# The 64x64 products of an attention stage gathered into two groups per quad on TensorE

## The chip, the cores and the metric

The kernel runs on one core of a Trainium2 chip, in one launch. The metric is device time in microseconds (us), of one execution from start to end; lower is better.

## What is computed

The reference is a block of a network on 128 sequences of 64 rows and 1024 columns. Cut to what matters here (float32 throughout, b over the sequences):

```
mixed = einsum('boi,bih->boh', agg_w, x) + agg_b        # 64x64 matrix per sequence, from cond
qkv   = mixed @ w_qkv.T + b_qkv                         # 1024 -> 3 * 512
scores = einsum('bhfc,bhtc->bhft', k, q), causal        # 8 heads of 64
vals  = einsum('bhft,bhfc->bhtc', softmax(scores, over f), v)
x = x + vals @ w_o.T + b_o
x = x + scale * (conv1d(x) + ctx + bias) @ (2 * kernel - 1)
```

`agg_w` and `agg_b` come from a small network on the condition vectors; the convolution has 9 taps and 4 groups over the 64 rows.

## The kernel before

The work is written by hand, each engine with its own list of instructions and semaphores between them. A setup turns and splits the weights; then `attend` does mixing, q/k/v and attention for all sequences, and `feed_forward` does the rest. The change lies in `attend` alone.

Two sequences make a pair (128 rows: one sequence on the lower 64 partitions, one on the upper), two pairs a quad; there are 32 quads. Full products of q, k and v are split into high and low parts, three matmuls for one. TensorE's list for one step q:

- `qk_part(q, 0..3)`: four parts of the transposed q and k of quad q, each 48 full matmuls of 128x256, into banks 0, 1, 0, 1 of `qkv_ps`
- `v_part(q, 0)` and `v_part(q, 1)`, called v0 and v1 below: V of each pair, 24 full matmuls of 128x512, into banks 0 and 1 of `qkv_ps`
- three kinds of corner product, 64x64 on a quarter of the array: `score` and `values` of the two pairs of quad q-1, and `mix_x` of the two pairs of quad q+1 (the first and the second mixing). A mixing is 32 instructions, both pairs' scores 32, a pair's values 16; each leaves two records in the trace, so the rows show 64, 64 and 32.

A part may begin only when the part two before it has been copied out of its bank: `bank_ready(q, i)` waits `qkv_out >= 6 * q + i - 1`. The counter `qkv_out` is raised by VectorE, in order, by `qk_part_out(q, 0..3)` (copies into `qk_t`) and `v_out` (copies into `v_sb`). For v0 (i = 4) the wait is thus for the copy of part 2.

VectorE's list for a step: copy of part 0; softmax of quad q-1's first pair, its normalising and its turn (`turn_probs`); copy of part 1; `add_bias` of the first mixing; cut, maximum and sum of the second pair's softmax; copy of part 2; normalising; copy of part 3; turn; `add_bias` of the second mixing; `v_out` of both pairs. In each softmax VectorE waits for GpSimd (`add_masked`) and for ScalarE (`exponent`). GpSimd takes, in this order, the first pair's `add_masked`, the first mixing's `low_part`, the second pair's `add_masked`, the second mixing's `low_part`. ScalarE takes the exponents, the `high_part` of the mixings, and `values_out`, which copies the values out of `vals_ps`.

The mixing's result goes through `add_bias` (VectorE), `high_part` (ScalarE) and `low_part` (GpSimd, counter `y_low`); `qk_part(q, 0)` waits for all of the quad's low parts: `pe.wait_ge(y_low, 4 * (q + 1))`.

In the step behind the last quad (q = 32) the last values are interleaved with `turn_wo`, which turns the output weights for `feed_forward`.

Of the kernel before, what the change touches and what calls it, by code (L numbers as in the profile page):

```python
# [36 lines left out]
def live(t, steps=PAIRS):  # L37

    return not isinstance(t, int) or 0 <= t < steps
# [8 lines left out]
def pair(q, e):  # L48

    return 2 * q + e, q, e  # L50
# [120 lines left out]
def attend(nc, x_rows, cond, fside, w0, b0, w1, b1, w2, b2, experts, bias_k, ctx_w, w_qkv, b_qkv,  # L171
# [8 lines left out]
    with ExitStack() as ctx:  # L180
# [95 lines left out]
        with nc.Block() as block:  # L276
# [153 lines left out]
            def _(act):  # L430
# [24 lines left out]
                                             ACT.Copy).then_inc(wt_hi, 1)  # L455

                def values_out(t, r, c):
                    act.wait_ge(vals_acc, t + 1)
                    if live(t - 2):
                        act.wait_ge(vals_stored[c], 16 * r)  # L460
                    for b in range(2):
                        rows = slice(SEQ * b, SEQ * b + SEQ)
                        nc.scalar.activation(vals[:, c, :, rows],
                                             vals_ps[b][:, c * HP * SEQ:(c + 1) * HP * SEQ].rearrange("p (a n) -> p a n", a=HP),
                                             ACT.Copy).then_inc(vals_out, 1)
# [54 lines left out]
            def _(dve):  # L520
# [88 lines left out]
                def v_out(t, q, e):  # L609
                    dve.wait_ge(qkv_acc, 6 * q + 4 + e + 1)  # L610
                    if live(t - 2):
                        dve.wait_ge(vals_acc, t - 1)
                    nc.vector.tensor_tensor(v_sb[:, e, :], qkv_ps[e][:, :], v_bias[:, :], ALU.add).then_inc(qkv_out, 1)
# [41 lines left out]
                def turn_probs(t, r, c):  # L655

                    dve.wait_ge(probs_ready, t + 1)
                    if live(t - 2):
                        dve.wait_ge(vals_acc, t - 1)
                    for b in range(2):  # L660
                        for i in range(2):
                            for j in range(2):
                                here, there = SEQ * b + TURN * i, SEQ * b + TURN * j
                                last = nc.vector.transpose(probs_t[there:there + TURN, c, :, TURN * i:TURN * (i + 1)],  # L664
                                                           probs[here:here + TURN, :, TURN * j:TURN * (j + 1)])
                    last.then_inc(probs_turned, 1)
# [11 lines left out]
                def step(r, c):  # L678
                    q = at(r, c, 0)[0]
                    if live(q, QUADS):  # L680
                        qk_part_out(q, 0)
                    if live(q - 1, QUADS):
                        softmax(*pair(q - 1, 0))
                        normalise(*pair(q - 1, 0))
                        turn_probs(*pair(q - 1, 0))
                    if live(q, QUADS):
                        qk_part_out(q, 1)
                    if live(q + 1, QUADS):
                        add_bias(*pair(q + 1, 0))
                    if live(q - 1, QUADS):  # L690
                        softmax(*pair(q - 1, 1))
                    if live(q, QUADS):
                        qk_part_out(q, 2)
                    if live(q - 1, QUADS):
                        normalise(*pair(q - 1, 1))
                    if live(q, QUADS):
                        qk_part_out(q, 3)
                    if live(q - 1, QUADS):
                        turn_probs(*pair(q - 1, 1))
                    if live(q + 1, QUADS):  # L700
                        add_bias(*pair(q + 1, 1))
                    if live(q, QUADS):
                        v_out(*pair(q, 0))
                        v_out(*pair(q, 1))

                run_setup(gate, tile_low, step)
# [14 lines left out]
            def _(pe):  # L721
# [90 lines left out]
                def v_part(q, e, slot):  # L812
                    bank_ready(q, 4 + e)
                    n = 0
                    for h in range(HC):
                        for y, w in ((y_hi, w_hi), (y_hi, w_lo), (y_lo, w_hi)):
                            last = pe.matmul(qkv_ps[e][:, :], y[:, slot, h, e * P:(e + 1) * P], w[:, h, 2 * PART:3 * PART],  # L817
                                             start=(n == 0), stop=(n == 3 * HC - 1))
                            n += 1
                    last.then_inc(qkv_acc, 1)  # L820
# [15 lines left out]

                def values(t, r, c):
                    pe.wait_ge(probs_turned, t + 1)
                    if live(t - 1):
                        pe.wait_ge(vals_out, 2 * t)  # L840
                    pe.nop(nofuse=True)
                    for a in range(HP):
                        for parity in range(2):
                            head = 2 * a + parity
                            for b in range(2):
                                rows = slice(SEQ * b, SEQ * b + SEQ)
                                last = pe.matmul(vals_ps[b][HEAD * parity:HEAD * parity + HEAD, (c * HP + a) * SEQ:(c * HP + a + 1) * SEQ],
                                                 v_sb[rows, c, head * HEAD:(head + 1) * HEAD], probs_t[rows, c, HP * parity + a, :],
                                                 start=True, stop=True)
                    last.then_inc(vals_acc, 1)  # L850
# [25 lines left out]
                def step(r, c):  # L876
                    q, _, slot = at(r, c, 0)
                    if live(q, QUADS):
                        qk_part(q, 0, slot)
                    if live(q - 1, QUADS):  # L880
                        score(*pair(q - 1, 0))
                        score(*pair(q - 1, 1))
                    if isinstance(q, int) and q == QUADS:
                        turn_wo(0, 1, 2, 3)
                    if live(q, QUADS):
                        qk_part(q, 1, slot)
                    if live(q + 1, QUADS):
                        mix_x(*pair(q + 1, 0))
                    if live(q, QUADS):
                        qk_part(q, 2, slot)  # L890
                    if live(q, QUADS):
                        qk_part(q, 3, slot)
                    if live(q - 1, QUADS):
                        values(*pair(q - 1, 0))
                    if isinstance(q, int) and q == QUADS:
                        turn_wo(4, 5)
                    if live(q + 1, QUADS):
                        mix_x(*pair(q + 1, 1))
                    if live(q, QUADS):
                        v_part(q, 0, slot)  # L900
                    if live(q - 1, QUADS):
                        values(*pair(q - 1, 1))
                    if live(q, QUADS):
                        v_part(q, 1, slot)

# [335 lines left out]
```

## Time and profile before

| what | us |
|---|---|
| median of 3 runs | 2355.19 (2355.14 to 2357.5) |
| the profiled execution | 2355.66 |
| its span, first to last instruction | 2353.9 |
| TensorE busy in the span | 2298.1 (98%) |
| VectorE / ScalarE / GpSimd busy | 1365.3 / 367.8 / 608.6 |

The span is the time from the first to the last instruction of the profiled execution. TensorE is by far the busiest engine; its matmuls overlap in the records (each row shows longer than the distance to the next), so what a piece of its work costs is read from starts, not from durations.

### The profile page before, as it was taken

The numbers are of one execution on the slowest core, as the hardware profiler recorded it, in microseconds if no ns is written. First come the engines' busy times: TensorE is split into PE (matmuls) and PEld (weight loads), VectorE is DVE, ScalarE is ACT, GpSimd is POOL, SyncE is SP. The second block draws the span as 40 slices with busy tenths as digits, with TensorE's granted clock in tenths as the row PEclk, the third lists the DMA queues.
The fourth block names the chain that finished last, engine by engine and source line by source line (L and its number), as shares of the span: only waits on it lengthen the run. The fifth ranks groups of instructions, "written<-read, shape, count | busy, mean of one in ns | idle before, by whom it ended". The sixth has DMA issues, their size and how long they took to land. (4 is left out here: it accounts for less than half of the span.)

```text
span 2353.9 us, 52891 instructions
## 1 busy us (share of the span) xinstructions
PE 2298.1 (98%) x21158; PEld 2034.5 (86%) x21158; DVE 1365.3 (58%) x1982; ACT 367.8 (16%) x620; POOL 608.6 (26%) x405
## 2 busy tenths in 40 slices
PE   6999999999999999999999699999999999999998
PEld 5999898989898989898989488888888888888887
DVE  4345454545454545454546667667766667666664
ACT  3011111111111111111111121111111111111111
POOL 1112121212121212121211233333333333333333
PEclk9999999999999999999999799999999999999999
DMA  6311111111111111111110276555555555555553
GB/s 211 100 48 45 49 47 47 43 51 43 52 43 51 43 52 43 51 43 51 43 51 15 72 211 197 187 182 191 192 190 178 192 192 191 180 191 190 191 184 114
DMA packets 173532, 261.58 MB, mean 111 GB/s; under 512 B 29557, under 2 KB 112501, under 8 KB 173173
## 3 DMA queue, kind: packets, MB, share of 16 engines
q1 hardware_dynamic: 173372, 259.06, 33.8%
q8 instruction: 148, 2.42, 0.4%
q14 instruction: 12, 0.09, 0.0%
HBM read 172.74 MB, written 86.25 MB: 110 GB/s over the span
## 5 line engine op out<-in xcount | busy, mean ns | idle before, releaser
L807 PE MATMUL qkv_ps<-y_hi,w_hi 128*128 128x256 f32 x2048 | 580.0, 283 | 8.5 <-issue 4.7
L807 PE MATMUL qkv_ps<-y_lo,w_hi 128*128 128x256 f32 x2048 | 572.8, 280 | 0.0
L807 PE MATMUL qkv_ps<-y_hi,w_lo 128*128 128x256 f32 x2048 | 571.4, 279 | 0.0
L807 PEld LDWEIGHTS qkv_ps<-y_hi,w_hi 128*128 128x128 f32 x2048 | 384.8, 188 | 19.3 <-issue 9.2
L1201 PE MATMUL ffn_ps<-signs,conv_lo 128*128 128x512 f32 x1024 | 401.4, 392 | 0.0
L1201 PE MATMUL ffn_ps<-signs,conv_hi 128*128 128x512 f32 x1024 | 401.3, 392 | 0.0
L807 PEld LDWEIGHTS qkv_ps<-y_lo,w_hi 128*128 128x128 f32 x2048 | 385.0, 188 | 0.8
L807 PEld LDWEIGHTS qkv_ps<-y_hi,w_lo 128*128 128x128 f32 x2048 | 385.0, 188 | 0.0
L1043 POOL TENSOR_TENSOR win_lo<-win,win_hi 128x1032 fp32r<-128x1032 f32 x64 | 170.1, 2658 | 635.0 <-ACT win_hi L1068 635.0
L413 POOL TENSOR_TENSOR y_lo<-y_sum,y_hi 128x512 fp32r<-128x512 f32 x128 | 162.5, 1291 | 652.5 <-ACT y_hi L479 652.5
L1143 DVE SCALAR_TENSOR_TENSOR result<-ffn_ps,scale_sb,x_res 128x512 f32<-128x512 f32 x128 | 147.3, 1150 | 155.6 <-PE ffn_ps L1201 155.6
L664 DVE STREAM_TRANSPOSE probs_t<-probs 32x256 f32<-32x256 f32 x512 | 223.1, 436 | 8.5
L1201 PEld LDWEIGHTS ffn_ps<-signs,conv_hi 128*128 128x128 f32 x1024 | 192.6, 188 | 40.0
L1201 PEld LDWEIGHTS ffn_ps<-signs,conv_lo 128*128 128x128 f32 x1024 | 192.4, 188 | 40.1
L604 DVE TENSOR_TENSOR qk_t<-qkv_ps,qk_bias 128x512 f32<-128x512 f32 x128 | 88.1, 688 | 219.4 <-PE score_ps L833 199.1
L1172 PE MATMUL out_ps<-wo_hi,vals_hi 128*128 128x512 f32 x512 | 201.3, 393 | 8.8 <-DVE x L1112 5.7
L817 PE MATMUL qkv_ps<-w_hi,y_hi 128*128 128x512 f32 x512 | 209.1, 408 | 0.5
L817 PE MATMUL qkv_ps<-w_hi,y_lo 128*128 128x512 f32 x512 | 202.5, 395 | 0.0
L817 PE MATMUL qkv_ps<-w_lo,y_hi 128*128 128x512 f32 x512 | 202.3, 395 | 0.0
L1172 PE MATMUL out_ps<-wo_lo,vals_hi 128*128 128x512 f32 x512 | 200.9, 392 | 0.0
L1172 PE MATMUL out_ps<-wo_hi,vals_lo 128*128 128x512 f32 x512 | 200.6, 392 | 0.0
L1112 DVE TENSOR_TENSOR x<-out_ps,x_res 128x512 f32<-128x512 f32 x128 | 145.1, 1136 | 93.5 <-PE out_ps L1172 93.5
(132 smaller groups left out, 3125.3 us busy)
## 6 DMA issues: line engine op xcount, KB each, us to landing
x_sb<-in_x_dram SPq DMA_DIRECT2D x64, 512.0 KB, 3.1
x_res<-in_x_dram SPq DMA_DIRECT2D x64, 512.0 KB, 4.2
x_d<-x SPq DMA_DIRECT2D x64, 512.0 KB, 3.0
win<-x_d SPq DMA_DIRECT2D x512, 64.0 KB, 2.9
x_res<-x_d SPq DMA_DIRECT2D x64, 512.0 KB, 5.2
out_dram<-result SPq DMA_DIRECT2D x64, 512.0 KB, 3.0
vals_d<-vals SPq DMA_DIRECT2D x64, 256.0 KB, 2.7
vals_in<-vals_d SPq DMA_DIRECT2D x64, 256.0 KB, 3.2
```

Of the source, the lines that this page charges most:

```text
L413: nc.gpsimd.tensor_tensor(y_lo[:, slot, :, cols], y_sum[:, :, rows], y_hi[:, slot, :, cols].bitcast(F32), ALU.subtract).then_inc(y_low, 1)
L604: nc.vector.tensor_tensor(qk_t[:, 2 * i:2 * i + 2, :], qkv_ps[i % 2][:, :].rearrange("p (a n) -> p a n", a=2), qk_bias[:, 2 * i:2 * i + 2] ...
L664: last = nc.vector.transpose(probs_t[there:there + TURN, c, :, TURN * i:TURN * (i + 1)], probs[here:here + TURN, :, TURN * j:TURN * (j + 1)])
L807: last = pe.matmul(qkv_ps[i % 2][:, half * 2 * P:(half + 1) * 2 * P], w[:, h, cols], y[:, slot, h, :], start=(n == 0), stop=(n == 3 * HC - 1))
L817: last = pe.matmul(qkv_ps[e][:, :], y[:, slot, h, e * P:(e + 1) * P], w[:, h, 2 * PART:3 * PART], start=(n == 0), stop=(n == 3 * HC - 1))
L1043: nc.gpsimd.tensor_tensor(win_lo[:, c].rearrange("p b g j -> p (b g) j"), win[:, c], win_hi[:, c].rearrange("p b g j -> p (b g) j").bitcas ...
L1112: nc.vector.tensor_tensor(x1[:, c, part, :], out_ps[b][:, :].rearrange("p (q j) -> p q j", j=NJ), x_phases[:, part, :], ALU.add).then_inc( ...
L1143: nc.vector.scalar_tensor_tensor(out=result[:, c, cols].rearrange("p (j q) -> p j q", q=PH), in0=ffn_ps[b][:, :].rearrange("p (j q) -> p j ...
L1172: last = pe.matmul(out_ps[b][:, :], v[:, c, a, :], w[:, a, b * BANK:(b + 1) * BANK], start=(n == 0), stop=(n == 3 * HP - 1))
L1201: last = pe.matmul(ffn_ps[b][:, :], m[:, c, p].rearrange("p g o -> p (g o)"), signs[:, p, b * BANK:(b + 1) * BANK], start=(n == 0), stop=( ...
```

## The change

The four kinds of step keep their instructions; their order on TensorE changes, and what has to follow on VectorE and ScalarE. On TensorE the first mixing moves from behind part 1 to directly behind the scores; v0 moves ahead of the values; the values of both pairs and the second mixing stand together between v0 and v1. Only the first pair's values wait for the copies of the quad before. On VectorE the copy of v0 moves ahead of the second mixing's bias add. On ScalarE the copy of the first pair's values waits until both pairs' products are done, since both lie in the same two banks.

```diff
                 def values_out(t, r, c):
-                    act.wait_ge(vals_acc, t + 1)
+
+                    act.wait_ge(vals_acc, 2 * (r + 1))
...
                     if live(q - 1, QUADS):
                         turn_probs(*pair(q - 1, 1))
+                    if live(q, QUADS):
+                        v_out(*pair(q, 0))
                     if live(q + 1, QUADS):
                         add_bias(*pair(q + 1, 1))
                     if live(q, QUADS):
-                        v_out(*pair(q, 0))
                         v_out(*pair(q, 1))
...
                 def values(t, r, c):
                     pe.wait_ge(probs_turned, t + 1)
-                    if live(t - 1):
+                    if c == 0 and live(t - 1):
                         pe.wait_ge(vals_out, 2 * t)
...
                         turn_wo(0, 1, 2, 3)
+                    if live(q + 1, QUADS):
+                        mix_x(*pair(q + 1, 0))
                     if live(q, QUADS):
                         qk_part(q, 1, slot)
-                    if live(q + 1, QUADS):
-                        mix_x(*pair(q + 1, 0))
                     if live(q, QUADS):
                         qk_part(q, 2, slot)
                     if live(q, QUADS):
                         qk_part(q, 3, slot)
+                    if live(q, QUADS):
+                        v_part(q, 0, slot)
                     if live(q - 1, QUADS):
                         values(*pair(q - 1, 0))
+                        values(*pair(q - 1, 1))
                     if isinstance(q, int) and q == QUADS:
                         turn_wo(4, 5)
                     if live(q + 1, QUADS):
                         mix_x(*pair(q + 1, 1))
-                    if live(q, QUADS):
-                        v_part(q, 0, slot)
-                    if live(q - 1, QUADS):
-                        values(*pair(q - 1, 1))
                     if live(q, QUADS):
                         v_part(q, 1, slot)
```

On TensorE, in the first quad of the loop, the place behind the scores reads thus before (`qkv_ps<-y_hi,w_hi 128x256` with a wait is the first matmul of a q/k part; the other matmuls of the part are left out; ISA and REGISTER_ALU rows are waits and the registers they need):

```order
L833 MATMUL score_ps<-qk_t 64x64 [waits qkv_out,scores_cut]
L833 MATMUL score_ps<-qk_t 64x64 x15
L807 MATMUL qkv_ps<-y_hi,w_hi 128x256 [waits qkv_out]
...
L776 ISA
L778 ISA [waits inputs_in0]
L784 MATMUL y_ps<-mix_sb,x_sb 64x64 [waits y_added]
L784 MATMUL y_ps<-mix_sb,x_sb 64x64 x31
```

And of the change, where lines of TensorE's list count two more:

```order
L835 MATMUL score_ps<-qk_t 64x64 [waits qkv_out,scores_cut]
L835 MATMUL score_ps<-qk_t 64x64 x15
L778 ISA
L780 ISA [waits inputs_in0]
L786 MATMUL y_ps<-mix_sb,x_sb 64x64 [waits y_added]
L786 MATMUL y_ps<-mix_sb,x_sb 64x64 x31
L809 MATMUL qkv_ps<-y_hi,w_hi 128x256 [waits qkv_out]
```

The first mixing (`y_ps`) has moved ahead of q/k part 1 and follows the scores with no full matmul between.

On TensorE, behind q/k part 3 of the same quad, before (`qkv_ps<-w_hi,y_hi 128x512` with a wait is the first matmul of a V part):

```order
L840 REGISTER_ALU [waits probs_turned]
L847 MATMUL vals_ps<-probs_t,v_sb 64x64 [waits vals_out]
L847 MATMUL vals_ps<-probs_t,v_sb 64x64 x15
L778 ISA [waits inputs_in1]
L784 MATMUL y_ps<-mix_sb,x_sb 64x64 [waits y_added]
L784 MATMUL y_ps<-mix_sb,x_sb 64x64 x31
L795 REGISTER_ALU
L817 MATMUL qkv_ps<-w_hi,y_hi 128x512 [waits qkv_out]
...
L847 MATMUL vals_ps<-probs_t,v_sb 64x64 [waits vals_out]
L847 MATMUL vals_ps<-probs_t,v_sb 64x64 x15
L795 REGISTER_ALU
L817 MATMUL qkv_ps<-w_hi,y_hi 128x512 [waits qkv_out]
```

And of the change:

```order
L797 REGISTER_ALU
L819 MATMUL qkv_ps<-w_hi,y_hi 128x512 [waits qkv_out]
...
L842 REGISTER_ALU [waits probs_turned]
L849 MATMUL vals_ps<-probs_t,v_sb 64x64 [waits vals_out]
L849 MATMUL vals_ps<-probs_t,v_sb 64x64 x15
L840 REGISTER_ALU
L849 MATMUL vals_ps<-probs_t,v_sb 64x64 [waits probs_turned]
L849 MATMUL vals_ps<-probs_t,v_sb 64x64 x15
L780 ISA [waits inputs_in1]
L786 MATMUL y_ps<-mix_sb,x_sb 64x64 [waits y_added]
L786 MATMUL y_ps<-mix_sb,x_sb 64x64 x31
L797 REGISTER_ALU
L819 MATMUL qkv_ps<-w_hi,y_hi 128x512 [waits qkv_out]
```

v0, with its wait on `qkv_out`, now comes directly behind q/k part 3, and the values of both pairs and the second mixing stand in one row behind it.

On VectorE, at the end of the same quad, behind the second pair's turn, of the change (`v_sb` are the copies of V, `y_sum` the bias add of the second mixing; before, both `v_sb` rows stood behind both `y_sum` rows):

```order
L665 STREAM_TRANSPOSE probs_t<-probs 32x8x32 x7
L611 REGISTER_ALU
L613 REGISTER_ALU [waits qkv_acc]
L614 TENSOR_TENSOR v_sb<-qkv_ps,v_bias 128x512 [waits vals_acc]
L672 ISA
L674 REGISTER_ALU [waits y_acc]
L675 TENSOR_TENSOR y_sum<-y_ps,aggb_sb 128x8x64 [waits y_low]
L672 REGISTER_ALU
L675 TENSOR_TENSOR y_sum<-y_ps,aggb_sb 128x8x64 [waits y_low,y_acc]
L611 REGISTER_ALU
L614 TENSOR_TENSOR v_sb<-qkv_ps,v_bias 128x512 [waits vals_acc,qkv_acc]
```

The copy of v0 stands ahead of the bias add, and nothing ahead of the turn has moved.

## Rows read from the trace of the kernel before

**Rows 1.** Stretches: length; busy of PE, PEld, DVE, ACT, POOL; PEclk, DMA.

```profile
130.00:1292.00 1162.00, 1154.19 (x14662) 1057.80 (x14662) 608.50 (x1186) 145.53 (x293) 223.72 (x176) 1.00 0.14 45
1310.70:1327.70 17.00, 6.10 (x80) 5.08 (x80) 14.33 (x30) 3.40 (x8) 1.62 (x2) 0.50 0.33 115
```

**Rows 2.** TensorE's timeline, scores: start, duration, records; last row: next quad's.

```profile
605.76 0.28 PE L807 MATMUL qkv_ps<-y_hi,w_lo 128*128 128x256 f32 x1
605.97 1.16 PE L833 MATMUL score_ps<-qk_t 64*64 64x64 f32 x64
607.06 0.38 PE L807 MATMUL qkv_ps<-y_hi,w_hi 128*128 128x256 f32 x1
607.28 0.28 PE L807 MATMUL qkv_ps<-y_lo,w_hi 128*128 128x256 f32 x1
...
612.70 0.28 PE L807 MATMUL qkv_ps<-y_hi,w_lo 128*128 128x256 f32 x1
...
645.98 0.39 PE L807 MATMUL qkv_ps<-y_hi,w_hi 128*128 128x256 f32 x1
```

**Rows 3.** TensorE's timeline, first values, second mixing, start of v0.

```profile
625.29 0.28 PE L807 MATMUL qkv_ps<-y_hi,w_lo 128*128 128x256 f32 x1
625.50 0.69 PE L847 MATMUL vals_ps<-probs_t,v_sb 64*64 64x64 f32 x32
626.01 1.11 PE L784 MATMUL y_ps<-mix_sb,x_sb 64*64 64x64 f32 x64
627.07 0.50 PE L817 MATMUL qkv_ps<-w_hi,y_hi 128*128 128x512 f32 x1
627.41 0.40 PE L817 MATMUL qkv_ps<-w_lo,y_hi 128*128 128x512 f32 x1
```

**Rows 4.** TensorE's timeline, end of v0, second values, start of v1.

```profile
632.54 0.40 PE L817 MATMUL qkv_ps<-w_hi,y_lo 128*128 128x512 f32 x1
632.87 0.69 PE L847 MATMUL vals_ps<-probs_t,v_sb 64*64 64x64 f32 x32
...
633.84 0.39 PE L817 MATMUL qkv_ps<-w_lo,y_hi 128*128 128x512 f32 x1
```

**Rows 5.** VectorE's timeline, same quad; in brackets idle time and releaser.

```profile
607.20 0.69 DVE L604 TENSOR_TENSOR qk_t<-qkv_ps,qk_bias 128x512 f32<-128x512 f32 x1 [6.41 <-PE score_ps L833]
...
617.46 0.69 DVE L604 TENSOR_TENSOR qk_t<-qkv_ps,qk_bias 128x512 f32<-128x512 f32 x1
...
623.33 0.69 DVE L637 TENSOR_REDUCE row_max<-scores 128x8 f32<-128x512 f32 x1 [3.32 <-POOL scores L405]
...
626.33 0.69 DVE L604 TENSOR_TENSOR qk_t<-qkv_ps,qk_bias 128x512 f32<-128x512 f32 x1
...
628.13 3.58 DVE L664 STREAM_TRANSPOSE probs_t<-probs 32x256 f32<-32x256 f32 x8
```

**Rows 6.** GpSimd's timeline, the first mixing's low parts in the same quad.

```profile
619.49 2.54 POOL L413 TENSOR_TENSOR y_lo<-y_sum,y_hi 128x512 fp32r<-128x512 f32 x2 [9.57 <-ACT y_hi L479]
```

**Rows 7.** VectorE's writes of qk_t, 140 to 1320: who waited (us, times).

```profile
  PEld qkv_ps L817: 1.7, 9
```

**Rows 8.** Timelines at start-up: a mixing, its bias add, its low parts.

```profile
43.11 1.99 PE L784 MATMUL y_ps<-mix_sb,x_sb 64*64 64x64 f32 x64 [4.53 <-DMA aggb_sb<-aggb_d]
45.14 1.29 DVE L674 TENSOR_TENSOR y_sum<-y_ps,aggb_sb 128x512 f32<-128x512 f32 x2 [4.88 <-PE y_ps L784]
46.58 2.50 POOL L413 TENSOR_TENSOR y_lo<-y_sum,y_hi 128x512 fp32r<-128x512 f32 x2 [44.64 <-ACT y_hi L479]
```

**Rows 9.** Timelines of quad 31: VectorE's copy of part 2, end of part 3.

```profile
1290.25 0.65 DVE L604 TENSOR_TENSOR qk_t<-qkv_ps,qk_bias 128x512 f32<-128x512 f32 x1
...
1290.97 0.28 PE L807 MATMUL qkv_ps<-y_hi,w_lo 128*128 128x256 f32 x1
```

**Rows 10.** Timelines at the end of the stage: the last values, copies of weights.

```profile
1319.69 1.08 ACT L484 ACTIVATE wo_hi<-qkv_ps 128x512 fp32r<-128x512 f32 x2
...
1324.70 1.13 PE L847 MATMUL vals_ps<-probs_t,v_sb 64*64 64x64 f32 x32 [6.28 <-DVE probs_t L664]
```

## Prediction

> **What bounds the kernel now.** I first read the table of busy time by stretch for the attention stage, where all edits lie: TensorE is busy 1154 of 1162 us at the full granted clock [rows 1], so what the stage costs is the length of TensorE's own sequence, and every new wait on it is paid in full. Then I read TensorE's timeline over one quad (four sequences) of the steady loop, from one end of the scores to the next, 607.06 to 645.98 us: 38.92 us [rows 2]. All the other quads with the full set of steps go by the same sequence. Two things are to be seen in it.
>
> First, each group of corner products (64x64, two records per product) costs more than its records. Between full matmuls the spacing is 0.118 us for the q and k parts (46 spacings from 607.28 to 612.70) [rows 2] and 0.233 us for the V parts (22 spacings from 627.41 to 632.54) [rows 3, 4]. From the last full matmul ahead of a group to the second one behind it, less two regular spacings, the cost is:
> - 64 records (scores): 607.28 - 605.76 - 2 x 0.118 = 1.28 us [rows 2]
> - 96 records (values and the second mixing): 627.41 - 625.29 - 0.118 - 0.233 = 1.77 us [rows 3]
> - 32 records (second pair's values): 633.84 - 632.54 - 2 x 0.233 = 0.83 us [rows 4]
>
> That is a line: 0.45 and 0.49 us for 32 records more, so 0.47 us (14.7 ns a record) and about 0.36 us for being a group at all. The quad has four groups: scores 64, first mixing 64 (whose neighbours on either side are the same full matmuls, so I price it as the scores), 96 and 32, together 5.16 us.
>
> Second, the first V group (v0) starts at 627.07 [rows 3], and VectorE ends its copy of q/k part 2 at 626.33 + 0.69 = 627.02 [rows 5]. They are the same event: v0 and part 2 share bank 0, and v0's wait on qkv_out asks for just that copy. In nine quads the trace even names it, as short waits of the V weight loads on the q/k copies [rows 7]. Today the corner work ahead of v0 fills TensorE's time until that copy is done, to within a few hundredths.
>
> Why the copy is so late: VectorE begins with part 0 behind the scores (607.20), works through the first pair's softmax, and reaches part 1 at 617.46. The second pair's masked scores come back from GpSimd only at 623.3 (VectorE sat idle 3.32 us for them) because GpSimd takes the low parts of the first mixing first, 619.49 to 622.03 [rows 6], and only then comes part 2 at 626.33 [rows 5]. It is one chain from the end of the scores, 19.96 us long, that does not depend on what TensorE does in the meantime as long as the first mixing and part 1 are in time.
>
> **The change, part by part.**
>
> First mixing right behind the scores: part 1 now comes about 1 us later, near 614.0 instead of 612.9, and VectorE wants it at 617.46 [rows 5]; the mixing is ready earlier than before, but VectorE's order still takes it behind part 1's copy. So the chain to part 2's copy keeps its 19.96 us: nothing there gets earlier. I take nothing for this edit in either direction.
>
> v0 ahead of the values: TensorE would now be ready for v0 at 627.07 - 1.28 - 1.77 + 0.94 (64 more records at 14.7 ns behind the scores) = 624.96 us, counted from the same end of the scores. Part 2's copy is still due at 627.02. So v0 waits 2.1 us and starts, as before, 0.05 us behind the copy. What the move saves ahead of v0 is all handed back as this wait. Term: 0.
>
> Behind v0: before, one group of 32 records, 0.83 us. Now 128 records (both pairs' values and the second mixing). By the line that is 1.77 + 0.47 = 2.24 us. Term: +1.41 us a quad. This is the corner work that used to be cover and now stands on the path. Bounds: with the smallest step per 32 records (0.45) it is 1.35 us; with the spacing of records inside the mixing, (627.07 - 626.01)/64 = 16.6 ns [rows 3], for all 96 it is 1.59 us. I take the line through three groups, as the nearest rows to a whole group.
>
> The second pair's values wait for its turned probabilities, ready at 628.13 + 3.6 = 631.7 [rows 5]; they now start near 627.07 + 5.7 + 0.5 = 633.3, so that wait costs nothing, with 1.6 us in hand. ScalarE's copies of the values now wait for both pairs, and behind the first stands its high part of the second mixing; but the products of both pairs end about 1 us before that mixing does, and two copies are short beside it. VectorE's copy of v0 ahead of the bias add runs in the same time.
>
> The second mixing is now nearer to the next quad's q/k part 0, which waits for its low part. At start-up, where nothing is in the way, that chain takes from the mixing's end at 45.10 to 49.08: 3.98 us (bias add, high part, low part) [rows 8]. v1 covers 24 x 0.233 = 5.6 us. It fits with 1.6 us to spare, so nothing.
>
> SyncE's loads of the next inputs wait on the bias adds, which move by at most some 3 us in a queue that has most of a quad in hand: nothing. The first quad has no scores or values, so its two mixings stay two single groups: nothing.
>
> Quad 31 has no mixing and VectorE's copy comes early enough: done at 1290.25 + 0.65 = 1290.90, with the last full matmul at 1290.97 [rows 9]. v0 can follow at once, and two groups of 32 become one of 64: 1.28 - 1.66 = -0.4 us.
>
> The tail: the turns of output weights 4 and 5 now stand behind the second pair's values (1324.70) instead of ahead, and ScalarE's two copies of them, 1.08 us, which began at 1319.69 before, come behind as well [rows 10]. Weights 6 and 7 and the bands follow those. From below 0 (hidden by the last store of values), from above 2.5 us (both copies, the two value copies and one subtraction in a row); I take +1.5 us, most of it being those 1.08 us.
>
> **The sum**, against the profiled execution's own 2355.66 us (span 2353.9): 30 quads have scores, values and mixings all together, 30 x 1.41 = 42.3; -0.4; +1.5: +43.4 us, so 2399.1. The profiled run is 0.5 us from the median, 2355.19, inside the spread of the runs. I forecast 2399 us. By the bounds, 30 x 1.35 - 0.4 + 0 = +40 and 30 x 1.59 - 0.4 + 2.5 = +50; with the wait's landing uncertain by 0.05 us a quad, 1.5 us either way: 2394 to 2407.
>
> **A rule that speaks for the change.** The rows show 0.36 us per group beyond its records. The Trainium skill, TensorEngine Tiling (Array Packing), under Key Properties, says that changing the tiling mode, not merely the tile, drains the engine; by that rule alone two drains fewer in each quad would give about 2336 us, the first rival below. The rows agree that an edge costs something. The same page, under PSUM Bottleneck, says that tiling hastens TensorE and not the emptying of PSUM; that is the side on which I come down, for the copy of part 2 is such an emptying.
>
> **The rivals.**
> - *The edges are saved and nothing waits (faster).* Four groups at 5.16 us become two of 128 records at 4.48: -0.68 a quad, 30 times -20.4, with the ends +1.1: 2336 us. For it: TensorE is the bound, and the edges are real. Against: the copy of part 2 would have to be done by 624.9 and is done at 627.02. It breaks even where that copy comes 1.4 us earlier. Chance 0.07.
> - *A partial shift, VectorE's chain being shorter by just about that much:* no change, 2355 to 2358. Nothing in the rows shortens it. Chance 0.03.
> - *The second mixing's chain comes too late for the next quad.* Putting VectorE's v0 copy (0.69) and the two value copies (0.66) into the 3.98 us still leaves 5.3 of 5.6 us. If it runs 0.7 us over, +21: 2420. Chance 0.06.
> - *The clock.* TensorE now idles 2.1 us in each quad beside 2 us of corner work. The granted clock was 1.00 throughout the stage and 0.50 where TensorE was busy only 6 of 17 us [rows 1]. If each idle stretch brought half rate for as long as itself, +1.05 x 30 = +32: 2431. With TensorE 95% busy I think it unlikely: 0.04.
>
> **How the numbers follow.** The forecast's mechanism has 0.80, and its own range is 2394 to 2407. I widen it to 2392 to 2411, for a chain of VectorE slightly shorter than now and for a mild form of the late mixing. A measurement of this kernel tells about 0.2% (5 us) from no change. Faster by more than that: the first rival and a little of the second, 0.08; within: 0.02; slower: 0.90.
>
> **What would show it.** In the profile after: corner rows of 128 records, two groups a quad; from the end of the scores' group (with the mixing's 1 us behind it) to v0 still 20.0 us; a wait of about 2 us ahead of v0, released by VectorE's copy into qk_t, some 30 times, 60 us in all, and TensorE's busy share in the stage down from 99% to about 95%; a quad of 40.3 us instead of 38.9. The next quad's part 0 should show no wait for y_lo, the second pair's values none for probs_t, and the clock should stay at 1.00. I am wrong if v0 starts well before 20.0 us behind the scores (then the chain had slack that I don't see), if a group of 128 records costs much other than 2.24 us, or if a second wait shows behind v1.

## The result and the profile after

The changed kernel takes 2408.2 us (median of 4 runs, 2407.15 to 2408.69); the kernel before took 2355.67 us on the same chip. The ratio is 1.0223 (95% interval 1.0208 to 1.0239): slower by 52.5 us, where 43 was forecast; 2408 lies inside the range given (2392 to 2411) and above the mechanism's own (2394 to 2407). The profiled execution took 2407.92 us, its span is 2406.2 us against 2353.9, a difference of 52.3.

The first line of the profile after, busy time by engine, and the stretch of the stage that answers to [rows 1]:

```profile
PE 2297.6 (95%) x21158; PEld 2040.8 (85%) x21158; DVE 1343.7 (56%) x1982; ACT 367.3 (15%) x620; POOL 607.1 (25%) x405
```

```profile
130.00:1340.00 1210.00, 1156.41 (x14634) 1066.06 (x14633) 607.11 (x1183) 144.13 (x292) 223.90 (x176) 0.98 0.13 43
```

TensorE is busy for 1156 of 1210 us, 95.6%, and idle for 53.6. Before it was busy 99%. The granted clock, the third number from the end, is no longer 1.00 but 0.98; this is not small print, as the next tables show.

TensorE's timeline over one quad of the changed kernel, from scores to scores, answers to [rows 2 to 4]:

```profile
586.45 0.28 PE L809 MATMUL qkv_ps<-y_hi,w_lo 128*128 128x256 f32 x1
586.66 1.16 PE L835 MATMUL score_ps<-qk_t 64*64 64x64 f32 x64
587.73 1.16 PE L786 MATMUL y_ps<-mix_sb,x_sb 64*64 64x64 f32 x64
588.82 0.38 PE L809 MATMUL qkv_ps<-y_hi,w_hi 128*128 128x256 f32 x1
...
605.61 0.27 PE L809 MATMUL qkv_ps<-y_hi,w_lo 128*128 128x256 f32 x1
607.75 0.50 PE L819 MATMUL qkv_ps<-w_hi,y_hi 128*128 128x512 f32 x1 [1.86 <-DVE qk_t L605]
...
613.22 0.40 PE L819 MATMUL qkv_ps<-w_hi,y_lo 128*128 128x512 f32 x1
613.54 1.16 PE L849 MATMUL vals_ps<-probs_t,v_sb 64*64 64x64 f32 x64
614.52 1.14 PE L786 MATMUL y_ps<-mix_sb,x_sb 64*64 64x64 f32 x64
615.60 0.50 PE L819 MATMUL qkv_ps<-w_hi,y_hi 128*128 128x512 f32 x1
615.93 0.40 PE L819 MATMUL qkv_ps<-w_lo,y_hi 128*128 128x512 f32 x1
...
626.99 1.16 PE L835 MATMUL score_ps<-qk_t 64*64 64x64 f32 x64
```

Two groups of 128 records stand where four groups stood. v0 begins at 607.75, 20.02 us behind the end of the scores (587.73); before it was 627.07 - 607.06 = 20.01 [rows 2, 3]. In front of it TensorE is idle for 1.86 us, and the bracket names VectorE's write of qk_t. The quad is 626.99 - 586.66 = 40.33 us long. VectorE's timeline of the same quad answers to [rows 5]:

```profile
587.96 0.69 DVE L605 TENSOR_TENSOR qk_t<-qkv_ps,qk_bias 128x512 f32<-128x512 f32 x1 [6.11 <-PE score_ps L835]
...
604.01 0.69 DVE L638 TENSOR_REDUCE row_max<-scores 128x8 f32<-128x512 f32 x1 [3.31 <-POOL scores L405]
...
607.00 0.69 DVE L605 TENSOR_TENSOR qk_t<-qkv_ps,qk_bias 128x512 f32<-128x512 f32 x1
```

The copy of part 2 ends at 607.69 and v0 follows 0.06 us later: one event, as before. GpSimd's low parts of the first mixing, still ahead of the second pair's masked scores, answer to [rows 6]:

```profile
600.18 2.54 POOL L413 TENSOR_TENSOR y_lo<-y_sum,y_hi 128x512 fp32r<-128x512 f32 x2 [9.48 <-ACT y_hi L480]
602.68 1.29 POOL L405 TENSOR_TENSOR scores<-scores,masked 128x512 f32<-128x512 f32 x1
```

The waits of TensorE in the stage (total, times, longest) answer to [rows 7]:

```profile
PE qkv_ps L819 <- DVE qk_t L605: 53.6, 29, 1.9
```

So far all is as forecast. What was not forecast is in the table by stretch, here the first of eleven stretches and the sum of all (the columns are those of [rows 1]):

```profile
239.00:242.40 3.40, 3.40 (x10) 2.65 (x9) 3.32 (x8) 0.00 (x0) 0.00 (x0) 0.50 0.00 0
...
sum 37.40, PE 37.40 PEld 29.08 DVE 36.49 ACT 0.00 POOL 0.00; mean PE 3.40 PEld 2.64 DVE 3.32 ACT 0.00 POOL 0.00
```

In eleven of the quads TensorE runs for 3.4 us at a granted clock of 0.50, which is the lower of its two levels (1.2 GHz). One of them on the timeline:

```profile
565.91 0.50 PE L819 MATMUL qkv_ps<-w_hi,y_hi 128*128 128x512 f32 x1 [1.91 <-DVE qk_t L605]
566.48 0.41 PE L819 MATMUL qkv_ps<-w_hi,y_lo 128*128 128x512 f32 x1
...
567.12 0.63 PE L819 MATMUL qkv_ps<-w_lo,y_hi 128*128 128x512 f32 x1
567.54 0.63 PE L819 MATMUL qkv_ps<-w_hi,y_lo 128*128 128x512 f32 x1
...
570.35 0.39 PE L819 MATMUL qkv_ps<-w_hi,y_hi 128*128 128x512 f32 x1
```

After the idle 1.91 us, v0 begins at its normal pace; from 567.12 the starts are 0.42 us apart instead of 0.233, until 570.35. v0's 24 starts take 7.01 us there and 5.47 elsewhere. A quad with such a stretch lasts 41.83 to 41.95 us, the others 40.24 to 40.33, but for three of 40.43 to 40.59: 1.55 us each, 17.1 us in all. The 29 waits are 1.69 to 1.93 us long. The lower clock follows eleven of the eighteen that last 1.89 us or longer, and none of the eleven shorter ones (1.69 to 1.88).

One part of the time fell. The steady loop does two quads in a pass, and at the end of each of 13 passes TensorE's sequencer jumps back. The jump, its count, least, median and longest time in ns and its first and last start (the 14th is the loop's exit), before:

```profile
L57 PEldq COMPARE_BRANCH  x14: 83/4607/4810, 202.2 to 1224.5; - x14
```

and after:

```profile
L57 PEldq COMPARE_BRANCH  x14: 76/3520/3865, 207.4 to 1273.3; - x14
```

Matmuls already in TensorE's queue cover most of this. Before, they ran out a little too early in each of the 13 passes. The first pass, before:

```profile
206.07 0.40 PE L817 MATMUL qkv_ps<-w_hi,y_lo 128*128 128x512 f32 x1
207.11 0.38 PE L807 MATMUL qkv_ps<-y_hi,w_hi 128*128 128x256 f32 x1 [0.65 <-issue]
```

By the starts of the matmuls these gaps were 0.28 to 1.00 us long, 9.4 us in all; after the change none is over 0.1 us.

From the scores of the first full quad to those thirty quads later the time is 1177.73 us before and 1226.99 after: +49.3. It is made of 30 x 1.385 = +41.5 (plain quads, that is, without such a stretch or gap), +17.1 (stretches at half rate) and -9.4 (gaps at the jump). The start of the stage gives +1.0 and its end with all that follows +2.1; the whole is 52.3. The +1.0 need not be the change's: in the eleven traces of this case the scores of the first full quad come anywhere from 94.3 to 97.8 us.

### The profile page after: what moved, and what is told of

Same layout as the page of the kernel before. It is cut to its first block and busy times, and to the rows that moved or that the text cites. A ratio compares the mean times of both kernels' runs of the same rounds, so it can differ in the third digit from the quotient of the medians.

```text
span 2406.2 us, 52877 instructions
## 1 busy us (share of the span) xinstructions
PE 2297.6 (95%) x21158; PEld 2040.8 (85%) x21158; DVE 1343.7 (56%) x1982; ACT 367.3 (15%) x620; POOL 607.1 (25%) x405
## 5 line engine op out<-in xcount | busy, mean ns | idle before, releaser
L819 PE MATMUL qkv_ps<-w_hi,y_hi 128*128 128x512 f32 x512 | 215.7, 421 | 54.8 <-DVE qk_t L605 54.8
L819 PE MATMUL qkv_ps<-w_lo,y_hi 128*128 128x512 f32 x512 | 209.5, 409 | 0.0
L819 PE MATMUL qkv_ps<-w_hi,y_lo 128*128 128x512 f32 x512 | 209.1, 408 | 0.0
```

## The experiments

The first four kernels ran on one chip, where the kernel before took 2355.19 us. The theory to test: v0 is tied to VectorE's copy of part 2, what is moved behind v0 is paid in full, and the wait that takes its place brings the lower clock as well. The rivals: TensorE's groups themselves cost the time, or the first mixing's new place does.

**The copy of part 2 earlier.** The changed kernel, with the copy placed right behind the cut of the second pair's scores, that is, ahead of VectorE's wait for GpSimd:

```diff
+                    if between is not None:
+                        between()
...
-                        softmax(*pair(q - 1, 1))
-                    if live(q, QUADS):
+                        softmax(*pair(q - 1, 1), (lambda: qk_part_out(q, 2)) if live(q, QUADS) else None)
+                    elif live(q, QUADS):
                         qk_part_out(q, 2)
```

> The changed kernel with VectorE's copy of q/k part 2 moved up, right behind the cut of the second pair's scores, where VectorE sat idle for 3.3 us. Theory 1 (the changed kernel loses by v0's wait on that copy): the wait ahead of v0 is gone, v0 starts near 17.9 us behind the scores instead of 20.0, a quad takes 38.2 us, the granted clock stays at 1.00 in the stage, and the time is about 2337 us, 20 us below the kernel before (some 9 us lower if the loop's gaps stay away as in the changed kernel). Rival (the corner products themselves got dearer by bunching): 2390 us or more, still slower than before. Rival (the second pair's values then wait for the turned probabilities, due at 24 to 24.6 us): up to 0.5 us a quad given back, 2350 us.

Measured: 2331.12 us (2329.66 to 2332.64), ratio 0.9896 (0.9881 to 0.9911). This version beats both kernels. VectorE's timeline of one quad, and below it TensorE's:

```profile
607.41 0.74 DVE L630 TENSOR_TENSOR scores<-score_ps,mask 128x256 f32<-128x256 f32 x2
608.07 0.68 DVE L605 TENSOR_TENSOR qk_t<-qkv_ps,qk_bias 128x512 f32<-128x512 f32 x1
...
611.46 0.69 DVE L640 TENSOR_REDUCE row_max<-scores 128x8 f32<-128x512 f32 x1 [2.71 <-POOL scores L405]
```

```profile
594.12 1.16 PE L837 MATMUL score_ps<-qk_t 64*64 64x64 f32 x64
...
613.04 0.28 PE L811 MATMUL qkv_ps<-y_hi,w_lo 128*128 128x256 f32 x1
613.15 0.39 PE L821 MATMUL qkv_ps<-w_hi,y_hi 128*128 128x512 f32 x1
```

The copy now lies in VectorE's idle time (2.71 us left of 3.31). v0 follows part 3 without a wait, and a quad takes 38.28 to 38.41 us, some 0.6 less than before. The first rival's sum, four groups at 5.16 us turned into two at 2.24, was -0.68. The stage in this kernel:

```profile
130.00:1270.00 1140.00, 1139.94 (x14719) 1058.27 (x14718) 613.59 (x1195) 144.14 (x292) 223.69 (x176) 1.00 0.14 46
```

No idle time, a clock of 1.00, no gap at the jump, and no wait for the turned probabilities either. So the groups do not cost the time; the copy's place does.

**The wait filled with needless work.** The changed kernel, with 15 full matmuls ahead of v0, into a bank that the values overwrite afterwards:

```diff
+                def fill(t, r, c, slot):
+                    if live(t - 1):
+                        pe.wait_ge(vals_out, 2 * t)
+                    for n in range(15):
+                        pe.matmul(vals_ps[0][:, 0:2 * P], w_hi[:, n % HC, 0:P], y_hi[:, slot, n % HC, :], ...)
```

> The changed kernel with 15 needless full matmuls of 128x256 (1.77 us) between q/k part 3 and v0, written to a bank that the values overwrite: TensorE works where it waited. If the half-rate stretches of the changed kernel come of the idle time ahead of v0, they vanish, v0 still starts at 20.0 us behind the scores, and the time falls by some 17 us to about 2391 us, though work was added. If they come of the bunched corner products, they stay, and the time stays at 2408 us. If the wait was not the path, the added work costs up to 53 us, 2460 us.

Measured: 2394.67 us (2390.97 to 2397.41), ratio 1.0162 (1.0146 to 1.0177). The waits and the stage:

```profile
PE qkv_ps L819 <- DVE qk_t L605: 0.5, 3, 0.2
```

```profile
130.00:1330.00 1200.00, 1197.02 (x15114) 1110.00 (x15113) 610.94 (x1192) 145.48 (x296) 226.30 (x178) 1.00 0.14 44
```

TensorE does more and the kernel is 13.5 us faster than the changed one. The quad still takes 40.3 us: the needless work costs nothing in the wait, since the copy sets v0. What vanishes are the stretches at half rate in the loop. One is left, ahead of the loop and behind another idle time, of 1.95 us; that quad takes 3.2 us more than the others.

**The first mixing's move alone.** The kernel before, with this one edit:

```diff
-                    if live(q, QUADS):
-                        qk_part(q, 1, slot)
                     if live(q + 1, QUADS):
                         mix_x(*pair(q + 1, 0))
+                    if live(q, QUADS):
+                        qk_part(q, 1, slot)
```

> The kernel before with the first half of the change alone: the first mixing right behind the scores. Theory 1 (VectorE's chain decides when v0 starts): the edge saved, 0.36 us a quad, turns into a wait ahead of v0; v0 still starts at 20.0 us, no change, 2354 to 2358 us. Rival (edges saved are gained): 30 x 0.36 = 11 us faster, 2345 us.

Measured: 2354.83 us (2353.4 to 2357.86), ratio 1.0 (0.9991 to 1.0009): nothing. The edge saved (what a group costs beyond its records) shows again as a wait ahead of v0 (8.4 us in 29 times, 0.29 each), and v0 stays 20.0 to 20.1 us behind the scores:

```profile
PE qkv_ps L817 <- DVE qk_t L604: 8.4, 29, 0.4
```

**The rest alone.** The changed kernel with the first mixing back behind part 1, the same two lines the other way:

```diff
-                    if live(q + 1, QUADS):
-                        mix_x(*pair(q + 1, 0))
                     if live(q, QUADS):
                         qk_part(q, 1, slot)
+                    if live(q + 1, QUADS):
+                        mix_x(*pair(q + 1, 0))
```

> The changed kernel with the first mixing put back behind q/k part 1: the second half of the change alone. Theory 1: the wait ahead of v0 is 1.7 us instead of 2.1, v0 still starts at 20.0 us, and a quad without a half-rate stretch takes 40.3 us as in the changed kernel; 2408 us if the clock falls as often, down to 2391 us if a shorter idle stretch makes it fall less often. Rival (each edge counts): 11 us slower than the changed kernel, 2419 us.

Measured: 2390.46 us (2388.25 to 2393.94), ratio 1.0151 (1.0136 to 1.0167). The waits and the stage:

```profile
PE qkv_ps L819 <- DVE qk_t L605: 45.9, 29, 1.6
```

```profile
130.00:1300.00 1170.00, 1124.12 (x14392) 1032.93 (x14392) 595.43 (x1160) 142.85 (x290) 221.19 (x174) 1.00 0.14 45
```

The quad is 40.3 us again, and the clock 1.00: with waits of at most 1.6 us no stretch runs at half rate, with waits of up to 1.9 eleven do. The kernel is 17.7 us below the changed one, against 17.1 from the eleven stretches. The two moves together thus cost more than the sum of each alone (0 and +35), because only together do they make the wait long enough to bring the lower clock.

The next four ran on another chip (the kernel before: 2354.97 us). Two ask how much of the early copy's gain the kernel before could have had without the change, one what the gaps at the jump hang on, one how far the wait must shrink.

**The early copy in the kernel before**, the edit of the first experiment:

> The kernel before with VectorE's copy of q/k part 2 moved up behind the cut of the second pair's scores, nothing else. Theory 1: in the order of before the corner work ahead of v0 already covers the copy to a few hundredths, so taking the wait away gains nothing that can be measured: 2353 to 2357 us, v0 at 20.0 us still (now because TensorE is busy until then). Rival (the copy was already costing the kernel before something): some 0.1 us in a part of the quads, 2352 us at best.

Measured: 2348.24 us (2346.12 to 2349.29), ratio 0.9971 (0.996 to 0.9981): 6.7 us faster, where at most three were expected. Over the thirty quads the trace shows 1174.2 us instead of 1177.7, 3.5 less: v0 starts 19.86 us behind the scores in twelve of them, against 19.94 to 20.01 before, and the gaps at the jump shrink from 9.4 to 7.5 us. Another 2.3 us lie behind the scores of quad 30 (1077.6 against 1079.9), but there the five kernels that do not differ in that part spread over 3.0 us (1077.6 to 1080.6). So about half of the gain is explained; the remainder is not.

**The load of x behind the jump.** SyncE's load of every second pair's x starts once VectorE's bias add is done; here it waits for GpSimd's low parts, which come later. The two smaller loads and the store behind it in SyncE's list come later with it:

```diff
-                        sp.wait_ge(y_added, 2 * (t - 1))
+                        sp.wait_ge(y_low if c == 1 else y_added, 2 * (t - 1))
```

> The kernel before with one wait of SyncE changed: the load of every second pair's x waits for the low part of the second mixing (about 4 us later) instead of its bias add. Theory: the gaps of 0.3 to 1.0 us at the loop's jump (9.4 us in all in the kernel before, none in the changed one) come of x loads in flight while TensorE's jump waits for its next instructions (4.1 to 4.8 us against 3.3 to 3.9); with the loads started behind the jump the gaps go, the jump's wait is 3.3 to 3.9 us, and the time is 2346 us. Rival (the gap comes of what stands ahead of the jump on TensorE: a single group of 32 records, and a wait for two semaphores): the gaps stay, 2355 us.

Measured: 2345.39 us (2344.64 to 2348.37), ratio 0.9963 (0.9951 to 0.9976), as expected from 9.4 us of gaps. SyncE's timeline at the first jump, the load in the kernel before (its jump starts at 202.2):

```profile
200.33 0.33 SPq L314 DMA_DIRECT2D x_sb<-in_x_dram  x1
```

in this kernel:

```profile
204.13 0.33 SPq L314 DMA_DIRECT2D x_sb<-in_x_dram  x1
```

and in the changed kernel (its jump starts at 207.4):

```profile
207.46 0.33 SPq L314 DMA_DIRECT2D x_sb<-in_x_dram  x1
```

The jumps of this kernel, and its TensorE at the end of the first pass:

```profile
L57 PEldq COMPARE_BRANCH  x14: 83/3360/3847, 203.3 to 1215.2; - x14
```

```profile
207.19 0.40 PE L817 MATMUL qkv_ps<-w_hi,y_lo 128*128 128x512 f32 x1
207.43 0.28 PE L807 MATMUL qkv_ps<-y_hi,w_hi 128*128 128x256 f32 x1
```

By the starts of these rows the load is issued 1.9 us ahead of the jump in the kernel before, 0.8 us behind it here, and with it (within 0.1 us) in the changed kernel, in every pass. With the load ahead the jump takes 4.1 to 4.8 us, otherwise 3.3 to 3.9, and the queue's matmuls then cover it: less than 0.1 us of gaps is left here. This is what the changed kernel gained without being meant to: its second mixing, and so the load that follows that mixing's bias add, come later.

What the jump waits for shows in the DMA records of the traces. Beside the queue for data they hold one of kind instruction, with packets of 16 KB (packets, MB and share in the kernel before):

```profile
q8 instruction: 148, 2.42, 0.4%
```

In every pass of all eleven kernels exactly one such packet starts within the jump, and the jump ends 0.9 to 1.5 us after that packet. In the kernel before it starts 1.2 to 2.5 us into the jump and takes 0.9 to 1.9 us; in this kernel and in the changed one it starts 0.9 to 1.05 us into the jump and takes 0.9 to 1.5. As far as these times show, this is how the load costs time: the packet starts later beside it, or takes longer.

**Both cheap edits in the kernel before**, the first mixing behind the scores and the early copy:

> The first half of the change alone (first mixing behind the scores) with VectorE's copy of part 2 moved up: one group's edge saved in each quad, and no wait that could take it back. Theory 1: 30 x 0.36 = 11 us faster, 2344 us, v0 at 19.65 us, loop gaps as before. Rival (an edge costs nothing by itself): 2355 us.

Measured: 2344.69 us (2341.72 to 2345.8), ratio 0.9953 (0.9939 to 0.9967), the time that was expected, but not by the sum that was expected: the early copy alone had already given 6.7 us. Over the thirty quads the trace shows 1164.3 us, 10.0 less than with the early copy alone: 0.8 in the gaps at the jump and 0.3 a quad for the edge. Of this only 3.6 us show in the whole time, as the stage starts 3.1 us later here and what follows it takes 3.0 us more. v0 starts 19.6 to 19.8 us behind the scores: with the copy out of the way the edge saved at the scores counts, and it did not in the experiment with the first mixing alone.

**Three needless matmuls instead of fifteen**, `range(3)` in the fill:

> The changed kernel with 3 needless full matmuls (0.35 us) ahead of v0 instead of 15. The idle time ahead of v0 falls from 1.86 us to about 1.5 us, which is what the second half of the change alone has, with the corner products bunched as in the changed kernel. If the length of the idle stretch decides on the half-rate stretches: none are left, 2391 us. If the first bunch of 128 records decides: they stay, 2408 us.

Measured: 2401.7 us (2394.61 to 2402.85), ratio 1.019 (1.0174 to 1.0205), between what the two theories gave. The wait ahead of v0 is at most 1.6 us here too (44.2 us in 29 times), and no V group runs at half rate. Two other stretches do; TensorE's timeline ahead of the first, and that stretch:

```profile
619.33 0.38 PE L809 MATMUL qkv_ps<-y_hi,w_hi 128*128 128x256 f32 x1 [1.92 <-issue]
```

```profile
620.90:624.30 3.40, 3.40 (x18) 3.40 (x18) 0.00 (x0) 0.00 (x0) 0.00 (x0) 0.50 0.00 0
```

Both stand behind an idle time of 1.9 us again (1.92 and 1.87), this time at the jump. That speaks for the length of the idle time as the cause and against v0's place in the program. What neither theory had in it are the gaps at the jump, 9.7 us in all, which are back in this kernel. The load and the jump of that pass:

```profile
613.20 0.33 SPq L314 DMA_DIRECT2D x_sb<-in_x_dram  x1
```

```profile
L57 PEldq COMPARE_BRANCH  x1: 5548/5548/5548, 613.5 to 613.5; - x1
```

The load is 0.3 us ahead of the jump, and the jump takes 5.5 us. So it goes through all 13 passes: in six the load is 0.3 to 0.6 us ahead and the jump takes 4.5 to 5.5 us; in seven it is within 0.1 us and the jump takes 3.3 to 3.8. The load's place, found in the experiment before, decides here within one and the same kernel. The packet of instructions shows why an issue so close ahead costs more than one 1.9 us ahead: in these six passes the load lands 2.5 to 3.0 us into the jump, and the packet starts at 2.1 to 3.2 us; in the kernel before the load lands at 1.1 to 1.4 us. That the packet stands in line behind the load is read from these times; no run tried it apart.

**The end of the stage.** On a third chip (the kernel before: 2355.14 us), the early copy with the turns of the output weights 4 and 5 between the values, as before:

```diff
                         values(*pair(q - 1, 0))
-                        values(*pair(q - 1, 1))
                     if isinstance(q, int) and q == QUADS:
                         turn_wo(4, 5)
+                    if live(q - 1, QUADS):
+                        values(*pair(q - 1, 1))
```

ScalarE's copies of these turns move ahead of its copies of the first pair's values in the same way.

> The changed kernel with VectorE's copy moved up, and in the step behind the last quad the order of before: the turns of output weights 4 and 5 and their copies ahead of the second pair's values. The forecast's term for the tail was 1.5 us; the changed kernel's trace shows 2.1 us more from the last quad's scores to the end, 0.4 us less for the merged group included. If the order of the tail is what costs it, this kernel's trace shows 2 us less there than the one with only the copy moved up, 2329 us; if it is the copies of the values waiting for both pairs, nothing changes, 2331 us.

Measured: 2331.86 us (2330.84 to 2332.62), ratio 0.9898 (0.9882 to 0.9915), no faster than without the edit: from the scores of quad 30 to the end it takes 1083.4 us, and 1082.0 without. The order of the turns is not what the tail pays for. The traces show what is. SyncE's first load of values for `feed_forward` stands in its list behind the store of the last quad's first values, and this store waits for ScalarE's copy of them. That load, and TensorE's first product in `feed_forward`, which waits for the low part of what was loaded, before (the last quad's scores start at 1304.03):

```profile
1320.26 0.37 SPq L283 DMA_DIRECT2D vals_in<-vals_d  x1
1332.91 0.80 PE L1172 MATMUL out_ps<-wo_hi,vals_hi 128*128 128x512 f32 x1 [3.06 <-DVE vals_lo L1099]
```

and after (the scores start at 1353.87):

```profile
1376.84 0.38 SPq L283 DMA_DIRECT2D vals_in<-vals_d  x1
1386.69 0.79 PE L1173 MATMUL out_ps<-wo_hi,vals_hi 128*128 128x512 f32 x1 [4.01 <-DVE vals_lo L1100]
```

From the last quad's scores the load comes after 16.2 us in the five kernels in which the copy does not wait for both pairs, and `feed_forward` starts after 28.9 to 29.4. In the six in which it does, this one included, the load comes after 23.0 us and `feed_forward` starts after 32.7 to 33.6.

## Why the prediction was right in its direction and short in its sum

**Right: the copy sets v0.** v0 starts 20.02 us behind the scores, with a wait named as VectorE's write of qk_t, 53.6 us in 29 times (60 in 30 were forecast). The early copy settles it: with the copy moved and nothing else, the same kernel is 77 us faster than the changed one.

**Right: the price of a group.** From the rows above, 615.93 - 613.22 - 2 x 0.233 = 2.24 us for 128 records, the value of the line through three groups. The other group of 128, the scores and the first mixing, costs a little more by the same working: the second matmul behind it starts at 589.04, so 589.04 - 586.45 - 2 x 0.118 = 2.35 us. It stands ahead of the wait, so this costs nothing in the changed kernel; with the early copy a quad gains 0.6 us and not 0.68. A plain quad has grown by 1.385 us; 1.41 was forecast, 41.5 against 42.3 us over thirty quads. Quad 31 gave -0.37 for the -0.4 forecast. The Trainium skill, TensorEngine Tiling (Array Packing), Key Properties, beside which the first rival stood, says that a change of tiling mode drains TensorE; the runs agree that an edge has a price, as two edges fewer are worth 0.6 us a quad as soon as the copy is out of the way, but none shows the drain itself.

**Right: what was costed at nothing on the other engines.** No wait for y_lo or probs_t shows in the stage, and the first mixing's move alone measured nothing.

**Wrong: "the clock should stay at 1.00".** This is the step that failed. It was priced as a rival, at +1.05 us for each of 30 quads, with a chance of 0.04. Measured are 1.55 us in 11 of 30 quads, +17.1 us. The reason given, "with TensorE 95% busy I think it unlikely", took a mean over the stage; but the rows at half rate stand behind single waits of 1.9 us, in a stage that is 95.6% busy. The wait itself had been forecast, at 2.1 us, and a row at 0.50 was in view [rows 1]; a single wait of that length should have weighed more than the mean. The Trainium skill, TensorE: Matmul & The Clock Gate, section "HAM oscillation — how this bites in real kernels", tells of a kernel whose recurring waits bring the clock down anew each time, so that the price is paid again with each wait. The trace agrees for eleven quads. In the other nineteen no lower clock follows, and seven of these have waits as long (1.89 to 1.93 us); which of the long waits are hit stays open.

**Missing: the gaps at the loop's jump.** The sum spoke of SyncE's loads as "nothing". The loads were in time for their users, but one of them, issued 1.9 us ahead of the jump, cost 9.4 us in the kernel before, and the later mixing moved it to the jump itself. The 8 us by which TensorE was not busy in the 1162 us of the stage [rows 1] were in the rows, and the prediction passed them over. This hid half of the clock's price: without it the kernel would have come out at about 2418 us, beyond the range. That the time lies inside the range is therefore in part luck: the range had been widened for a shorter chain of VectorE and a late mixing, and neither came, while two terms that the sum did not have, +17.1 and -9.4, partly cancelled. Without both the kernel would by these numbers stand at 2400.5 us, beside the 2399 forecast: what was summed for the quads was right.

**Mis-sized: the tail.** It took +1.5 of the bounds 0 to 2.5, most of it for the copies of the turned weights; the whole end gave +2.1 where -0.4 + 1.5 = +1.1 was forecast. The last values and the turns of weights 4 and 5, after, answer to [rows 10]:

```profile
1374.53 1.13 PE L849 MATMUL vals_ps<-probs_t,v_sb 64*64 64x64 f32 x32 [8.40 <-DVE probs_t L665]
1375.59 1.97 PE L862 MATMUL qkv_ps<-ident,wo_rows 128*128 128x128 f32 x8
```

The turns now stand behind the last values, as argued. Yet putting them back won nothing. What the traces show in their place is the copy of the first pair's values, which now waits for both pairs: it holds up the load for `feed_forward` by 6.7 us, and `feed_forward` starts 3.9 us later. The prediction counted the value copies only as work in a row, in its upper bound. No run took this wait away by itself, and as the rest of the run spreads over 3 us among the traces, the +2.1 is not known to better than that.

## What to carry to other kernels

Find the event that the critical engine's next big step waits for, and move that event first; work taken out of a wait's cover comes back at its full price behind it. In this kernel a single copy moved up by a few rows turned the same reordering from 52 us lost into 24 us won. Judge the clock by each single idle time that a change makes, against the rows at either level, and not by a stage's mean busy share; and look at what ends the small idle times of an almost full engine too, since their sum may move the other way.

## What the runs showed of the hardware

- In the changed kernel 3.4 us at the lower clock followed eleven of eighteen idle times of 1.89 to 1.93 us on TensorE, and none of eleven of 1.69 to 1.88. Waits of at most 1.6 us ahead of v0, in two kernels, were followed by none. Three more idle times of 1.87 to 1.95 us, two at the jump and one ahead of the loop, were followed by it too.
- Needless matmuls in such an idle time made the kernel 13.5 us faster.
- A backward jump on TensorE's sequencer took 3.3 to 3.9 us (once 4.2) with a 512 KB load issued with it or behind it, 3.7 to 5.1 with one issued 1.9 to 2.4 us ahead of it, and 4.5 to 5.5 with one issued 0.3 to 0.6 us ahead. The Trainium skill, Runtime: NRT & Kernel Launch, section "Instruction fetch mechanics", says that a taken branch whose target lies outside the window of instructions then held stalls until a DMA has fetched it. The traces agree: each of the 143 jumps holds the start of one 16 KB packet of instructions and ends 0.9 to 1.5 us after it.
